# Mixture-of-experts row gathers: four at once and then paced six ahead, in place of eight at once and eight ahead

**Profiler page.** One profiled execution on the slowest core, in us unless ns is written; L12 is line 12 of the kernel. 1 busy time (PEld: TensorE's weight loads), 2 busy tenths in 40 slices (PEclk: granted clock), 3 DMA queues, 4 the chain that ended last, 5 costly groups with the idle time before them and its releaser, 6 DMA issues. The chain is left out here.

```text
span 268.3 us, 5603 instructions; the slowest of 8 cores (260.7 to 268.3 us)
## 1 busy us (share of the span) xinstructions
PE 240.3 (90%) x2225; PEld 177.4 (66%) x2225; DVE 181.7 (68%) x307; ACT 122.1 (46%) x271; POOL 85.2 (32%) x91
## 2 busy tenths in 40 slices
PE   7897989599999979999969999998999989887585
PEld 2333385499999969999463236795978955644463
DVE  0399567824946659873024689889989734879992
ACT  2544517013351415332218279952997444645231
POOL 2000000473857767654100056994000300002200
PEclk9999965959999997999999999999999999999779
DMA  6999703310111110100420000000000000000011
GB/s 139 322 301 346 232 5 90 90 49 20 51 39 43 39 53 29 42 29 31 123 56 1 0 0 2 0 5 2 2 2 5 2 5 2 0 0 0 0 42 39
DMA packets 8986, 15.02 MB, mean 56 GB/s; under 512 B 1472, under 2 KB 6560, under 8 KB 8960
## 3 DMA queue, kind: packets, MB, share of 16 engines
q1 hardware_dynamic: 6432, 11.12, 14.0%
q0 software_dynamic: 1472, 3.02, 3.5%
q10 hardware_dynamic: 1056, 0.52, 0.7%
HBM read 12.10 MB, written 2.56 MB: 55 GB/s over the span
## 5 line engine op out<-in xcount | busy, mean ns | idle before, releaser
L609 POOL DMA_INDIRECT moe_picked<-moe_rows_dram,moe_token x23 | 26.1, 1135 | 54.0 <-DVE moe_token L699 48.0
L740 DVE TENSOR_TENSOR moe_h<-moe_b,moe_silu 128x512 f32<-128x512 f32 x23 | 15.8, 687 | 25.2 <-PE moe_b L809 8.8
L623 POOL DMA_INDIRECT moe_back_dram<-moe_y_rows,moe_dest x23 | 26.3, 1142 | 20.3 <-ACT moe_y_rows L881 16.6
L801 PE MATMUL moe_b<-moe_picked_t,moe_staged 128*128 128x128 f32 x184 | 27.1, 294 | 0.5 <-issue 0.5
L818 PE MATMUL moe_y<-moe_staged_down,moe_h 128*128 128x128 f32 x184 | 25.3, 278 | 2.2 <-issue 2.2
L1203 PEld LDWEIGHTS l1a_quad<-l1a_q_pair,l1a_k_pair 128*64 128x64 f32 x768 | 23.0, 138 | 5.0 <-issue 3.4
L809 PE MATMUL moe_b<-moe_picked_t,moe_staged 128*128 128x128 f32 x184 | 25.8, 285 | 0.0
L801 PEld LDWEIGHTS moe_b<-moe_picked_t,moe_staged 128*128 128x128 f32 x184 | 25.1, 210 | 0.9 <-issue 0.6
L1203 PE MATMUL l1a_quad<-l1a_q_pair,l1a_k_pair 128*64 128x32 f32 (+1 forms) x768 | 23.8, 223 | 1.3 <-ACT l1a_ranks L1422 0.7
L818 PEld LDWEIGHTS moe_y<-moe_staged_down,moe_h 128*128 128x128 f32 x184 | 22.7, 193 | 3.0 <-issue 2.5
L809 PEld LDWEIGHTS moe_b<-moe_picked_t,moe_staged 128*128 128x128 f32 x184 | 23.9, 202 | 0.1
(11 more groups left out here) (279 smaller groups left out, 484.2 us busy)
## 6 DMA issues: line engine op xcount, KB each, us to landing
moe_weights<-in_moe_weights SPq DMA_DIRECT2D x8, 768.0 KB, 13.6
l_wide<-in_l_wide SPq DMA_DIRECT2D x1, 856.5 KB, 18.3
x<-in_x SPq DMA_DIRECT2D x2, 256.0 KB, 4.4
moe_rows_dram<-moe_rows SPq DMA_DIRECT2D x2, 256.0 KB, 2.4
moe_back<-moe_back_dram SPq DMA_DIRECT2D x2, 256.0 KB, 4.1
moe_back<-moe_back_dram ACTq DMA_DIRECT2D x2, 256.0 KB, 5.0
out_x<-x SPq DMA_DIRECT2D x4, 128.0 KB, 1.8
moe_picked<-moe_rows_dram,moe_token POOLq DMA_INDIRECT x23
```

What stands on the lines that cost most here:

```text
L609: pool.indirect_dma_start(out=picked[:, b, :], out_offset=None, in_=rows_dram, in_offset=bass.IndirectOffsetOnAxis(ap=token[:, b:b + 1], a ...
L623: pool.indirect_dma_start(out=back_dram, out_offset=bass.IndirectOffsetOnAxis(ap=dest[:, b:b + 1], axis=0), in_=y_rows[:, b, :], in_offset ...
L740: TT(h[:, b % DEEP, :], b3[b % 2][:], silu[:, b % 2, :], ALU.mult).then_inc(h_ready, 1)
L801: last = mm(b1[q % 2][:, c * P:(c + 1) * P], staged[:, q % DEEP, SILU_W + c * P:SILU_W + (c + 1) * P], picked_t[:, q % DEEP, :], start=Tru ...
```

**Timings so far.**

| what | value |
|---|---|
| measured, median of 3 (lowest to highest) | 268.56 us (268.25 to 271.1) |
| the profiled execution: its own time | 270.12 us |
| its span (slowest core; all cores 260.7 to 268.3) | 268.3 us |
| busy: PE, PEld, DVE, ACT, POOL | 90%, 66%, 68%, 46%, 32% |
| mixture stage: first gather to last scatter's start | 50.3 to 128.0 us |

**Computes.**

```python
def _L0_ffn_ref(hidden_states, gate_w, w1, w2, w3):
    x = hidden_states.reshape(-1, H)                 # H = 128
    logits = x @ gate_w.T                            # E = 8 experts
    routing_weights, selected = phi_routing(logits)  # top 2 per token
    wte = jnp.zeros((T, E), x.dtype).at[jnp.arange(T)[:, None], selected].add(routing_weights)
    out = jnp.zeros_like(x)
    for e in range(E):
        h = jax.nn.silu(x @ w1[e].T) * (x @ w3[e].T) # F = 512
        out = out + wte[:, e:e + 1] * (h @ w2[e].T)
    return out.reshape(B, S, H)
# around it
x = x + _L0_attn_ref(_layernorm(x))
x = x + _L0_ffn_ref(_layernorm(x))
x = x + _L1_attn_ref(_layernorm(x))
x = x + _L1_ffn_ref(_layernorm(x))
```

**Modification.**

`AHEAD` stays 8 as the number of semaphores. Four gathers are issued at once. Gathers 4 and 5 wait until 3 and 4 blocks have been turned. After that the gather of block b+6 is issued ahead of the scatter of block b, once b+4 blocks have been turned. All 23 gathers and 23 scatters remain.

```diff
-    AHEAD = len(gathered)
+    AHEAD, OUT, EARLY = len(gathered), 6, 4
...
             pool.wait_ge(rows_stored, 16 * SEQS)
             pool.wait_ge(step, TOKENS)
-            for b in range(AHEAD):
+            for b in range(EARLY):
+                gather(b)
+            for b in range(EARLY, OUT):
+                pool.wait_ge(picked_turned, b - 1)
                 gather(b)
             for b in range(BLOCKS):
-                if b + AHEAD < BLOCKS:
-
-                    pool.wait_ge(picked_turned, b + 1)
-                    gather(b + AHEAD)
+                if b + OUT < BLOCKS:
+
+                    pool.wait_ge(picked_turned, b + OUT - 2)
+                    gather(b + OUT)
                 pool.wait_ge(y_ready, b + 1)
                 pool.indirect_dma_start(out=back_dram, ...).then_inc(scattered, 16)
```

**Effect.** Change in run time: +1.1%.

| | before | with the change |
|---|---|---|
| median of the runs beside each other | 268.33 us (266.71 to 271.1, 6 runs) | 272.27 us (271.28 to 289.5, 6 runs) |
| ratio, 95% interval | | 1.0108 (1.0067 to 1.0150): slower |
| profiled execution, its own time | 270.12 us | 271.28 us |
| its span, slowest core | 268.3 us | 269.5 us |

What follows compares the result with a forecast made beforehand. The prediction took TensorE to bound the stretch in which the change acts. Its sum was 268.56 us less 0.3 us for less company in the burst, giving 268.3 us, with a range of 266.3 to 269.7 us.

Steps and rivals of the forecast that it cites:

- TensorE bounds the stage: Where the change acts, TensorE is busy nearly throughout from 55 to 80 us, waiting for gathers only twice, 3.7 us in all.
- the gathers at the start can be paced: At the start, gather 4 would go out at 56.7 us and land near 59.4, ahead of its turn at 61.81.
- the burst: At the start, gathers 4 to 7 following at once; the change removes this, for an estimated gain of 0.3 us.
- The gain of 0.3 us: Less company in the burst at the start, estimated from TensorE's gap of 0.26 us in 60 to 65 us.
- about three blocks, some 9 us: Later gathers go out this far ahead of their turns, against a scatter and gather of about 1.1 us each and 2.7 us.
- A landing was put at 2.7 us: Time from the first gather's start (50.29) to the turn that waited for it (53.0), used for later gathers too.
- The gather's row of 1.1 us: A later gather's time, set with a scatter of about 1.1 us and the 2.7 us against some 9 us.
- The way to slower: Some cores miss a paced gather by 1 to 2 us, TensorE's clock falls, costing about 2.5 us: 272.5 us; chance 0.07.

**Why the prediction was wrong.**

The main cause: with six gathers ahead a gather starts about 4.2 us before TensorE turns its block, where it had 9.6 to 10 us on a core without delays, and on the cores of one die that isn't enough. TensorE, which bounds the stage, waits there for late gathers. In the changed kernel these waits are 1.6 to 3.6 us on each core of die 0 (2.75 us in the mean) in the stretch from the turn of block 5 to that of block 22, and none on die 1; that stretch grew from 50.0 to 52.6 us in the mean on die 0 and stayed at 47.4 us on die 1. The 52.6 us less the waits are 49.9 us, the 50.0 us of before, so these traces leave no other growth in the stretch to be explained. Six at once and six ahead, without any pacing, took 270.23 us beside 269.05 us (ratio 1.0050, 1.0011 to 1.0088) with waits of 1.3 to 3.3 us on each core of the irregular die, the one on which some blocks take longer in every kernel, before the change too. Seven ahead had no waits behind the first two blocks and took 0.9997 (0.9957 to 1.0036); five ahead had them on both dies and took 277.39 us in its one run.

**TensorE bounds the stage, and the gathers at the start can be paced.** Right as far as was measured. Seven ahead behind a paced start of four gathers took 0.9994 of the kernel before (0.9952 to 1.0036, from two runs), so neither the burst nor its absence is worth more than that interval. The gain of 0.3 us that the sum took off for the missing burst was not seen.

**From block 7 on a gather was to go out about three blocks, some 9 us, ahead of its turn.** This is the step that failed. Three blocks is what the gather's own wait allows: the gather of block b+6 may go once b+4 blocks are turned. But POOL runs in order, and in the changed kernel the gather of block 7 stands behind the scatter of block 0, which is released later. The trace of the slowest core before, from which the prediction took its rows, already gave the times: the turn of block 5, the first scatter at 65.45 us, the next gather, and the turn of block 7.

```profile
65.39 0.27 PE L788 MATMUL moe_pt<-matrices,moe_picked 128*128 128x128 f32 x1
...
66.96 1.40 POOL L609 DMA_INDIRECT moe_picked<-moe_rows_dram,moe_token  x1 [0.27 <-issue]
...
70.96 0.27 PE L788 MATMUL moe_pt<-matrices,moe_picked 128*128 128x128 f32 x1
```

From 66.96 to 70.96 us are 4.0 us. Two blocks of 2.79 us, less 1.3 to 1.6 us for the scatter and the step to the next instruction, leave 4.0 to 4.3 us; the changed kernel has 4.1 us for block 8 on core 4. The 9 us are what the kernel with eight ahead has.

**A landing was put at 2.7 us.** Right for the even die, die 1, and too small for some gathers of the other. On die 1 the change has 2.6 us in the median, counted from the start of the gather's row. On die 0 the late gathers show their landing by the turn that waited: 80.70 to 84.68 us is 4.0 us on core 3, and all twelve of them took 2.5 to 4.2 us. They had also started late, because POOL came to them late (on core 3 ScalarE's copy and with it the scatter ahead were late): the turn was then 1.5 to 2.9 us away, and not 4.2 us. So the 4.2 - 2.6 = 1.6 us to spare were lost partly to the late start and, for some gathers, partly to the landing. The Trainium skill, DMA: Bandwidth & Descriptors, section "Anatomy of one DMA — SWDGE (gpsimd) path", gives 2.0 us and the bytes over 436e3 for a transfer issued by GpSimd; for 64 KB that is an estimate of 2.15 us. The traces show more, 2.6 us on die 1 and 2.5 to 4.2 us for late gathers of die 0, and the measurement decides.

**The gather's row of 1.1 us.** It was used rightly as POOL's time alone. On die 1 the row of a gather lasts 0.98 us, and its data are there 2.6 us after it starts. The Trainium skill, Perfetto Trace Analysis, section "DMA Instruction — SWDGE (GPSIMD)", says the same: the profiler's end of such an instruction is the end of the last descriptor, not of the data. The trace agrees.

**The way to slower was a paced gather that misses its turn by 1 to 2 us on some cores, and then a fall of the clock: 272.5 us.** The first half of this is what happened, on three blocks of each core of die 0, with 0.2 to 1.7 us each, and not on one. The second half did not: the granted clock over the stretch was 1.00 on all four cores of die 0. That its 272.5 us lie near the 271.5 us measured is luck, as 2.5 us of it were for the clock. The chance given to it, 0.07, was low for the reason above: the 9 us left some 4 us to spare (9 less 1.1, 1.1 and 2.7) where 1.6 us are there, and all rows were read from one core.

**The size.** The ratio of 1.0108 is 2.9 us on 268.3 us, and the gather waits of 2.75 us per core on die 0 are about that. This is a rough check, with one trace on each side, and the traced execution of the kernel before, at 270.12 us, was one of its longer ones. The distance alone, on another chip, came to 0.50% with an interval that ends at 0.88%, and the full change to 1.08% from 0.67% on. The intervals overlap; whether the paced start adds something to six ahead on the slowest core is not settled. Less their waits of 2.2 us in the mean, the 52.3 us of six ahead without pacing are 50.1 us, close to the 49.9 us with pacing, which speaks against a cost of the pacing in that stretch. A repeat of the full change has one run, 269.3 us beside 269.0 us, too little to tell; its waits were 1.8 to 4.2 us a core.

**What the explanation doesn't cover.** A paced start with eight ahead took 1.0076 (1.0037 to 1.0115) where nothing was expected if the distance alone costs time. It has no gather waits behind the first two blocks. On the irregular die TensorE has 2.5 to 4.2 us in the stretch with nothing issued to it, where the kernel before has 0.5 to 2.1 us, and three of the four cores have the lower clock for a while after it; the stretch takes 53.3 us in the mean. The first scatter starts 3.5 us later than with seven at once (65.82 against 62.29 us on core 1). Whether the late scatters cause the stalls was not tried. With seven ahead behind the paced start the stretch took 50.8 us, against 49.8 us with seven at once, so a small cost of the paced start is not excluded either. Why copies and scatters come late and descriptors take longer on one die stays open.

**What to carry to other kernels.**

Measure the distance of a prefetch from the event that releases it to the use: two blocks of 2.79 us less the scatter ahead of it were 4.2 us, not the six blocks that the source names. Compare it with the worst core, not with the median of one: on one die no gather was late, and on the other gathers started up to 2.7 us late and took up to 4.2 us. When the buffers are there anyway, a shorter distance gives nothing back: seven ahead was level, six cost 0.5 to 1.1%, five 3% in one run.

**What the runs showed of the hardware.**

- The two dies run this stage differently with the same program. On the even one every block takes 2.79 us and 17 blocks take 47.4 us on all four cores, in every kernel with six or more ahead. On the other, single blocks take 0.6 to 3.4 us more already in the kernel before (17 blocks in 48.3 to 52.2 us), at a granted clock of 1.00 over the stretch on three of the cores and 0.97 on the fourth. In the first and last sessions it was die 0, on the chip between them die 1. What makes these blocks late was not tried.
- GpSimd's descriptors for a gather take 0.99 to 1.01 us in the mean on the even die, in the stretch, and 1.11 to 1.20 us on the other, where 4 to 7 of 16 take over 1.3 us (full change, first session).
- In some of these stalls TensorE, ScalarE and VectorE stop together, and the trace names no event of the core that they wait for. In the kernel with a paced start and eight ahead, TensorE did 3, 1 and 2 matmuls at 84.70, 85.48 and 86.22 us, with 0.28 to 0.91 us between.
- The granted clock fell to 0.52 (the 1.2 GHz level) from 87 to 90 us after such stalls (TensorE busy 1.62 us of the 3.00 us before), and stayed at 1.00 through single gather waits of up to 1.7 us.
